# A four-layer graph attention network: half of the first MLP product moved in TensorE's list, a result moved to another buffer, the loop's seam moved

**Trace summary.** One profiled execution on the slowest core, in us unless ns is written; L12 is line 12 of the kernel. 1 busy time (PEld: TensorE's weight loads), 2 busy tenths in 40 slices (PEclk: granted clock), 3 DMA queues, 4 the chain that ended last, 5 costly groups with the idle time before them and its releaser, 6 DMA issues.

```text
span 4486.3 us, 125998 instructions
## 1 busy us (share of the span) xinstructions
PE 4020.5 (90%) x48676; PEld 3119.6 (70%) x48676; DVE 3716.9 (83%) x7308; ACT 2598.4 (58%) x4935; POOL 1009.6 (23%) x716
## 2 busy tenths in 40 slices
PE   6899998899899999999999999999999999999974
PEld 4677766777767677767677667777667777676763
DVE  5688888888888888888888888888888888888886
ACT  2556555656555656555666555665556565556552
POOL 0122212222222222212222212222122222222221
PEclk8999999999999999999999999999999999999987
DMA  2111111111111111111111111111112111111110
GB/s 73 44 42 49 56 42 46 58 41 49 53 44 47 54 41 54 51 42 51 51 39 58 46 42 57 46 45 56 41 46 58 41 50 53 44 46 53 40 48 29
DMA packets 108206, 215.97 MB, mean 48 GB/s; under 512 B 17824, under 2 KB 19616, under 8 KB 107744
## 3 DMA queue, kind: packets, MB, share of 16 engines
q1 hardware_dynamic: 93120, 158.25, 11.5%
q0 software_dynamic: 13824, 50.34, 3.4%
q10 hardware_dynamic: 800, 0.00, 0.0%
HBM read 190.58 MB, written 17.96 MB: 46 GB/s over the span
## 4 chain that ended last, share of the span: by engine, by line
PE 61%; DVE 16%; issue 10%; ACT 7%; DMA 5%; DVEq 0%; ACTq 0%; POOL 0%; SPq 0%; POOLq 0%
PE bank L1122 32%; PE bank L1203 19%; ACT tm L1056 4%; DMA f_rows<-f_dram 3%; PE bank L1231 3%; DVE tm L844 3%; PE bank L1248 3%; PE bank L1114 3%; DVE nm L850 3%; DVE regionB L830 2%; DVE regionC L837 2%; DMA f_dram<-rows 1%; ACT rows L1008 1%; DVE mx L680 1%; ACT xTB L958 1%
## 5 line engine op out<-in xcount | busy, mean ns | idle before, releaser
L1056 ACT ACTIVATE tm<-f_rows,steep 128x512 bf16<-128x512 f32 x2048 | 1291.0, 712 | 86.1 <-PE bank L1203 42.3
L1203 PE MATMUL bank<-regionC,tm 128*128 128x65 bf16 x12288 | 494.8, 203 | 187.3 <-DVE regionC L837 161.1
L1203 PEld LDWEIGHTS bank<-regionC,tm 128*128 128x128 bf16 x12288 | 463.9, 104 | 202.3 <-issue 197.0
L596 POOL TENSOR_TENSOR regionC<-regionC 128x520 bf16<-128x520 f32 x256 | 392.0, 1550 | 937.5 <-DVE regionC L837 937.5
L590 POOL TENSOR_TENSOR rstd<-ve,minus_half 128x4 f32<-128x4 f32 x128 | 142.7, 1114 | 1998.9 <-DVE ve L809 1998.9
L1203 PE MATMUL bank<-regionC,nm 128*128 128x65 bf16 x12288 | 467.2, 197 | 48.5 <-DVE nm L850 48.5
L1203 PEld LDWEIGHTS bank<-regionC,nm 128*128 128x128 bf16 x12288 | 431.5, 100 | 60.5 <-issue 32.9
L1122 PE MATMUL bank<-wx,regionA 128*128 128x256 f32 (+1 forms) x2048 | 462.5, 381 | 1.9 <-DVE wx L632 1.9
L1122 PE MATMUL bank<-regionA 128*128 128x512 f32 x1024 | 461.7, 599 | 0.0
L1203 PEld LDWEIGHTS bank<-regionB,tm 128*128 128x128 bf16 x12288 | 400.8, 97 | 50.8 <-issue 41.8
L844 DVE TENSOR_TENSOR tm<-tm,maskT 128x2048 bf16<-128x2048 bf16 x256 | 363.9, 1421 | 74.3 <-ACT tm L1056 73.7
(11 more groups left out here) (155 smaller groups left out, 7065.2 us busy)
## 6 DMA issues: line engine op xcount, KB each, us to landing
f_rows<-f_dram SPq DMA_DIRECT2D x576, 256.0 KB, 3.3
x_in<-in_x_dram POOLq DMA_DIRECT2D x32, 512.0 KB, 4.3
xB<-in_x_dram POOLq DMA_DIRECT2D x32, 512.0 KB, 4.4
out_dram<-tC POOLq DMA_DIRECT2D x32, 512.0 KB, 3.4
w<-in_L_gnn_mlp_w_dram SPq DMA_DIRECT2D x2, 512.0 KB, 6.8
regionC<-in_adj_dram SPq DMA_DIRECT2D x1, 1024.0 KB, 8.6
wx<-in_L_gnn_W_fc_dram SPq DMA_DIRECT2D x1, 1024.0 KB, 10.8
f_dram<-rows SPq DMA_DIRECT2D x64, 2.0 KB
```

Source lines behind the costliest of these rows:

```text
L596: gp.tensor_tensor(flat(x2, t), flat(x1, t), upper(x1, t), ALU.subtract).then_inc(L[l].rest2_ready.sem, 1)
L1056: act.activation(tm[tm_slot[job]][:, t, :], f1_rows[f1_slot["f1", l, h]][:, :], ACT.Relu, scale=STEEP, bias=L[l].steep[:, t, h:h + 1]).the ...
L1203: last = pe.matmul(out[:, t * n:(t + 1) * n], w[:, j, t * P:(t + 1) * P], x, start=(t == 0 and j == 0 and part == 0), stop=(t == NT - 1 an ...
```

**Starting point.**

| what | before |
|---|---|
| time, median of 3 (lowest, highest) | 4489.43 us (4486.64, 4494.09) |
| the profiled execution | 4487.84 us, span 4486.3 us |
| TensorE (PE) busy | 4020.5 us, 90% |
| VectorE (DVE) busy | 3716.9 us, 83% |
| ScalarE (ACT) busy | 2598.4 us, 58% |
| GpSimd (POOL) busy | 1009.6 us, 23% |
| mean granted TensorE clock | 0.952 of full speed |
| chain that ended last | PE 61%, DVE 16%, issue 10%, ACT 7%, DMA 5% |

**Reference program.**

```python
def _L0_gnn_ref(x, adj, ...):
    out = relu(x @ mlp1_w + mlp1_b)            # mlp1: 256 -> 512
    residual = out
    out = _gat(relu(out), None, W_fc, a_fc)    # attention 0, no mask, 512 features
    out = elu(out) + residual
    out = relu(out @ mlp2_w + mlp2_b)          # mlp2: 512 -> 256
    residual = out
    out = _gat(relu(out), adj, W_hand, a_hand) # attention 1, masked
    out = elu(out) + residual
    return relu(out)

def _gat(inp, mask, W, a):
    h = inp @ W
    e = leaky_relu((h @ a[:F])[:, :, None] + (h @ a[F:])[:, None, :], 0.2)
    return elu(softmax(where(mask, e, -9e15)) @ h)

x = layernorm(x + L0(x, adj))
x = layernorm(x + L1(x, adj))   # attention 2: 8 heads, prior, output product (wout)
x = layernorm(x + L2(x, adj))   # attention 3: 4 heads, masked
x = layernorm(x + L3(x, adj))   # attention 4: 4 heads, masked
```

**Modification.** TensorE's list is turned: it now begins at attention 3's heads, and what stood before them (`score.3`, `h.1.2`, `h.1.3`, `rows.1`) stands at its end, with every other step one iteration further behind. `xT.0` moves from behind attention 3's heads to just before `score.3`, and `mlp1.0` and `mlp1.1` move from behind attention 1's output to just before the heads; `mlp1.2` and `mlp1.3` stay. ScalarE's copies of `xT.0` now come ahead of `h.1.0`, and those of `mlp1.0` and `mlp1.1` ahead of `exps.1`. `mlp2`'s result (`o3T`) is kept in `hpA`, layer 0's quotient buffer, and no longer in `xTA`, and the waits on buffers follow. GpSimd's list begins with `load_x`, ahead of `rstd.2`, `load_res` and `rstd.4`. The deepest lag grows from 3 to 4, so that one more iteration is unrolled at either end. VectorE's list is unchanged.

```diff
     "tensor": """
-        ~~score.3 ~h.1.2 ~h.1.3 ~rows.1 ~~heads.3.0.0 ~~heads.3.1.0 ~score.1 ~~heads_n.3.0.0 ~~heads.3.2.0
...
-        ~~heads.3.3.0 ~~heads_n.3.2.1 ~~heads.3.2.1 ~~heads.3.3.1 ~~heads_n.3.3.0 ~~heads_n.3.3.1 ~~skip.0
-        xT.0 ~res.0 ~wide_out.1.0 ~res.1 ~wide_out.1.1 ~wide_out.1.2 ~wide_out.1.3 mlp1.0 mlp1.1 mlp1.2 mlp1.3
-        ~~xT.4 ~~h.4.0 ~~h.4.1 ~~h.4.2 ~~h.4.3 ~xT.2 ~skip.2 ~~rows.4 ~h.2.0 ~h.2.1 ~h.2.2 ~~score.4 ~h.2.3
...
-        ~rows.3 h.1.0 h.1.1""",
+        ~~~heads.3.0.0 ~~~heads.3.1.0 ~~score.1 ~~~heads_n.3.0.0 ~~~heads.3.2.0 ~~~heads_n.3.0.1
...
+        ~~~heads_n.3.2.1 ~~~heads.3.2.1 ~~~heads.3.3.1 ~~~heads_n.3.3.0 ~~~heads_n.3.3.1 ~~~skip.0 ~~res.0
+        ~~wide_out.1.0 ~~res.1 ~~wide_out.1.1 ~~wide_out.1.2 ~~wide_out.1.3 ~mlp1.2 ~mlp1.3 ~~~xT.4 ~~~h.4.0
...
+        ~~wout.0 ~~wout.1 ~mlp2.0 ~mlp2.1 ~~xT.3 ~~h.3.0 ~~h.3.1 ~~h.3.2 ~~h.3.3 ~~rows.3 ~h.1.0 ~h.1.1 xT.0
+        ~~score.3 ~h.1.2 ~h.1.3 ~rows.1 mlp1.0 mlp1.1""",
     "scalar": """
-        ~h.1.0 ~h.1.1 ~~exps.3 ~h.1.2 ~h.1.3 ~~step.3.0 ~~step.3.1 ~rows.1 ~~step.3.2 ~~step.3.3 ~exps.1
-        ~~elu.3.0 ~~elu.3.1 xT.0 ~elu.1.0 ~elu.1.1 mlp1.0 mlp1.1 ~~xT.4 ~~h.4.0 mlp1.2 ~~h.4.1 ~~h.4.2 mlp1.3
+        xT.0 ~h.1.0 ~h.1.1 ~~exps.3 ~h.1.2 ~h.1.3 ~~step.3.0 ~~step.3.1 ~rows.1 ~~step.3.2 ~~step.3.3 mlp1.0
+        mlp1.1 ~exps.1 ~~elu.3.0 ~~elu.3.1 ~elu.1.0 ~elu.1.1 ~~xT.4 ~~h.4.0 mlp1.2 ~~h.4.1 ~~h.4.2 mlp1.3
     "gpsimd": """
-        load_x ~~rest2.3.0 ~~rest2.3.1 ~~rest2.3.2 ~~rest2.3.3 ~~~store_y ~~rstd.3 ~rstd.1 ~~rest2.4.0 ~~rest2.4.1
-        ~~rest2.4.2 ~~rest2.4.3 ~rest2.2.0 ~rest2.2.1 ~rest2.2.2 ~rest2.2.3 pT_sum.0 pT_sum.1 pT_sum.2 ~rstd.2
-        load_res ~~rstd.4""",
+        load_x ~~rstd.2 ~load_res ~~~rstd.4 ~~rest2.3.0 ~~rest2.3.1 ~~rest2.3.2 ~~rest2.3.3 ~~~store_y
+        ~~rstd.3 ~rstd.1 ~~rest2.4.0 ~~rest2.4.1 ~~rest2.4.2 ~~rest2.4.3 ~rest2.2.0 ~rest2.2.1 ~rest2.2.2
+        ~rest2.2.3 pT_sum.0 pT_sum.1 pT_sum.2""",
...
-        A.o3T = A.xT
+        A.o3T = A.hp[:, :, :].rearrange("p t d -> p (t d)").rearrange("p (k n) -> p k n", k=KD)
...
@@ GpSimd, pT_sum, k == 0, from the second graph on
                             gp.wait_ge(L[0].sum2.sem, L[0].sum2.upto(r, 0))
+                            gp.wait_ge(product_done["res",].sem, product_done["res",].upto(r, 0))
@@ VectorE, divide, c == 0
                         dve.wait_ge(rden_ready.sem, rden_ready.upto(r, 1))
+                        if follows(r):
+                            dve.wait_ge(product_done["res",].sem, product_done["res",].upto(r, 0))
@@ ScalarE
                 def xT(r, l):
-                    if l == 0:
-                        if follows(r):
-                            act.wait_ge(product_done["res",].sem, product_done["res",].upto(r, 0))
                     if follows(r):
-                        before = product_done[{0: ("h", 1), 2: ("wout",), 3: ("h", 4), 4: ("h", 3)}[l]]
+                        before = product_done[{0: ("mlp1",), 2: ("wout",), 3: ("h", 4), 4: ("h", 3)}[l]]
...
                 def mlp2(r, c):
+                    if c == 0 and follows(r):
+                        act.wait_ge(product_done["h", 1].sem, product_done["h", 1].upto(r, 0))
+                        act.wait_ge(product_done["res",].sem, product_done["res",].upto(r, 0))
```

More of the change, by code:

```diff
@@ L34 @@
     "sync": """
-        ~~f1.3.0 ~~f1.3.1 ~~f1.3.2 ~~f1.3.3 ~fw.1 ~f1.1.0 ~~fw.4 ~~f1.4.0 ~~f1.4.1
-        ~~f1.4.2 ~fw.2 ~~f1.4.3 ~f1.2.0 fw.0 ~f1.2.1 ~f1.2.2 f1.0.0 ~f1.2.3 ~f1.2.4 ~f1.2.5 ~f1.2.6 ~f1.2.7
-        ~fw.3""",
+        ~~f1.3.0 ~~f1.3.1 ~~f1.3.2 ~~f1.3.3 ~fw.1 ~f1.1.0 ~~fw.4 ~~f1.4.0 ~~f1.4.1 ~~f1.4.2 ~fw.2 ~~f1.4.3
+        ~f1.2.0 fw.0 ~f1.2.1 ~f1.2.2 f1.0.0 ~f1.2.3 ~f1.2.4 ~f1.2.5 ~f1.2.6 ~f1.2.7 ~fw.3""",
     "tensor": """
-        ~~score.3 ~h.1.2 ~h.1.3 ~rows.1 ~~heads.3.0.0 ~~heads.3.1.0 ~score.1 ~~heads_n.3.0.0 ~~heads.3.2.0
@@ L40 @@
-        ~~heads_n.3.0.1 ~~heads_n.3.1.0 ~~heads_n.3.1.1 ~~heads.3.0.1 ~~heads.3.1.1 ~~heads_n.3.2.0
-        ~~heads.3.3.0 ~~heads_n.3.2.1 ~~heads.3.2.1 ~~heads.3.3.1 ~~heads_n.3.3.0 ~~heads_n.3.3.1 ~~skip.0
-        xT.0 ~res.0 ~wide_out.1.0 ~res.1 ~wide_out.1.1 ~wide_out.1.2 ~wide_out.1.3 mlp1.0 mlp1.1 mlp1.2 mlp1.3
-        ~~xT.4 ~~h.4.0 ~~h.4.1 ~~h.4.2 ~~h.4.3 ~xT.2 ~skip.2 ~~rows.4 ~h.2.0 ~h.2.1 ~h.2.2 ~~score.4 ~h.2.3
-        h.0.0 ~rows.2 h.0.1 h.0.2 ~score.2 h.0.3 ~~heads_n.4.0.0 rows.0 ~~heads.4.0.0 ~~heads_n.4.0.1
@@ L45 @@
[L45 to L49, removed]
@@ L50 @@
-        wide_out.0.2 wide_out.0.3 ~oT skip.3 ~wout.0 ~wout.1 mlp2.0 mlp2.1 ~xT.3 ~h.3.0 ~h.3.1 ~h.3.2 ~h.3.3
-        ~rows.3 h.1.0 h.1.1""",
+        ~~~heads.3.0.0 ~~~heads.3.1.0 ~~score.1 ~~~heads_n.3.0.0 ~~~heads.3.2.0 ~~~heads_n.3.0.1
+        ~~~heads_n.3.1.0 ~~~heads_n.3.1.1 ~~~heads.3.0.1 ~~~heads.3.1.1 ~~~heads_n.3.2.0 ~~~heads.3.3.0
+        ~~~heads_n.3.2.1 ~~~heads.3.2.1 ~~~heads.3.3.1 ~~~heads_n.3.3.0 ~~~heads_n.3.3.1 ~~~skip.0 ~~res.0
+        ~~wide_out.1.0 ~~res.1 ~~wide_out.1.1 ~~wide_out.1.2 ~~wide_out.1.3 ~mlp1.2 ~mlp1.3 ~~~xT.4 ~~~h.4.0
@@ new lines @@
+        ~~~h.4.1 ~~~h.4.2 ~~~h.4.3 ~~xT.2 ~~skip.2 ~~~rows.4 ~~h.2.0 ~~h.2.1 ~~h.2.2 ~~~score.4 ~~h.2.3 ~h.0.0
+        ~~rows.2 ~h.0.1 ~h.0.2 ~~score.2 ~h.0.3 ~~~heads_n.4.0.0 ~rows.0 ~~~heads.4.0.0 ~~~heads_n.4.0.1
+        ~~~heads.4.1.0 ~~~heads.4.0.1 ~~~heads_n.4.1.0 ~~~heads.4.1.1 ~~~heads.4.2.0 ~~~heads.4.2.1
+        ~~~heads_n.4.1.1 ~~~heads_n.4.2.0 ~~~heads.4.3.0 ~~~heads_n.4.2.1 ~~~heads.4.3.1 ~score.0 ~~all_v.0
+        ~~all_v.1 ~~~heads_n.4.3.0 ~~~~skip.4 ~~~heads_n.4.3.1 ~~heads.2.0.0 ~~heads.2.0.1 ~~heads.2.1.0
@@ L52 @@
+        ~~all_v.2 ~~all_v.3 ~~heads.2.2.0 ~~heads.2.1.1 ~~heads.2.2.1 ~~heads.2.3.0 ~den ~wide_out.0.0
+        ~~heads.2.3.1 ~~heads.2.4.0 ~~heads.2.5.0 ~~heads.2.4.1 ~wide_out.0.1 ~~skip.1 ~~heads.2.6.0
+        ~~heads.2.5.1 ~~heads.2.6.1 ~~heads.2.7.0 ~~heads.2.7.1 ~wide_out.0.2 ~wide_out.0.3 ~~oT ~skip.3
+        ~~wout.0 ~~wout.1 ~mlp2.0 ~mlp2.1 ~~xT.3 ~~h.3.0 ~~h.3.1 ~~h.3.2 ~~h.3.3 ~~rows.3 ~h.1.0 ~h.1.1 xT.0
+        ~~score.3 ~h.1.2 ~h.1.3 ~rows.1 mlp1.0 mlp1.1""",
     "vector": """
```

**Forecast.** It took the kernel, where the change acts, as bound by a chain from TensorE through layer 3's scores and VectorE's unbroken stretch to its norm. 0.9 + 0.5 = 1.4 us, times 28 = 39 us, gave 4450 us, range 4420 to 4484.

**After the run.** About level: a run takes 0.42% more time than it did.

The changed kernel took 4513.6 us (median of 7 runs, 4504.41 to 4518.03), the kernel before beside it 4494.09 us: a ratio of 1.0042, 95% interval 1.003 to 1.0054, about 19 us slower. Forecast were 4450 us and a gain.

The account below looks back on a forecast made before the run.

Parts of the forecast that it names:

- a hole priced at nothing: Half of mlp1 (3.5 us) fills the 4.35 us hole ahead of the heads; it reopens before the transposes, nearly no gain kept.
- The two terms of the sum: Per iteration, 0.9 us from the seam leaving the score's path plus 0.5 us of TensorE's lag behind layer 3's norm: 1.4 us.
- the seam's leaving the score product's way: At layer 3's score: 1.88 us issue time gone, xT.0's about 1.0 us instead; score and VectorE's stretch 0.9 us sooner.
- The other term: At the transposes behind layer 3's norm: the 0.5 us by which TensorE lags that norm is won.
- overfill the hole at the heads by 1 us: Mlp1's half and the seam, 5.4 us, overfill the hole before the heads by about 1 us, which TensorE makes good later.
- The factor of 28: The 1.4 us gain an iteration was multiplied by 28 loop iterations, giving 39 us.
- The rival that was named: Issue time stays on the path, xT.0 and its copies delay the score 0.9 us, 28 times: 4515 us; slower given 0.08.

**Why the prediction was wrong.**

**The outcome and its main cause.** The change has one part that gains and two that cost, and they were separated in time. Turning TensorE's list alone, which moves the loop's seam, made the kernel faster (ratio 0.9941, about 26 us). Adding `xT.0` ahead of the score, with ScalarE's copies, the new buffer and GpSimd's new order, gave back about 17 us (0.9979). Adding `mlp1.0` and `mlp1.1` ahead of the heads cost about 28 us more (1.0042). So the main cause is that half of mlp1 was moved. It took work from TensorE just ahead of `xT.4`, where a hole of 2.87 us opened; in 20 of the 24 iterations read from the trace TensorE's clock was low behind the hole (granted 0.62 in one of them), over `xT.4` and `h.4`, which are on the path to attention 4's scores, and `h.4` took 5.09 us on average and not 3.87. With that half of mlp1 put back, `xT.4` started within 0.2 us of the same time and `h.4` took 3.87 us in all 24.

**The step that failed: a hole priced at nothing.** The prediction saw that the hole would open again before `xT.4`, and counted it as neither gain nor loss, with the work behind it at its old durations. A hole's price lies in what runs right behind it. At the heads the low clock cost nothing that counts: with the list turned alone the hole there grew to 5.60 us, the first 64 head matmuls took 3.70 us, and `xT.4` still came 1.8 us sooner, as the heads wait for VectorE anyway. At `xT.4` the same clock delays everything behind: `xT.4` began 1.0 us sooner than before and `xT.2`, behind `h.4`, 0.3 us later. Computing `mlp1.3` twice in the hole, with the order unchanged, left 1.16 us of it, and `h.4` was back at 3.87 us in all 24 iterations. That shows that the idle time, and not the order, made `h.4` slow. The Trainium skill (TensorE: Matmul & The Clock Gate, What's actually happening) says that the throttled clock is the default and that activity releases it; by that rule less work ahead of `h.4` can slow `h.4`, and the traces agree, with 5.09 us against 3.87.

**What the clock cost an iteration.** The changed kernel's own trace shows it. In the 4 iterations of 24 in which `h.4` kept the full clock the period was 134.35 us on average; in the 17 in which it didn't, and nothing else was slow, it was 136.01. That is 1.7 us an iteration. The kernel before had 135.75. So where the clock stayed up the change won 1.4 us, which is the size that was forecast for an iteration; 4 iterations are few, and that the agreement is this close is in part luck, since `xT.4` came 1.0 us sooner than before and not 1.4, as the next paragraph shows.

**The two terms of the sum.** Predicted was 0.9 us from the seam's leaving the score product's way, and "VectorE's whole stretch with it". The score came 1.1 us sooner (19.2 against 20.3 us), since `xT.0` cost 0.65 us there and not 1.0. But `norm.3`, the layer norm at the end of VectorE's stretch, came only 0.6 us sooner. It isn't that the stretch can't follow: with the list turned alone both the score and the norm came 1.8 us sooner. It is that ScalarE now copies `xT.0` before attention 1's features and attention 3's exponentials, so VectorE's `products.3`, with which its stretch begins, came only 0.5 us sooner; with those copies behind the exponentials it was 1.1, of which 0.8 reached the norm. The other term, 0.5 us by which TensorE lagged behind the norm, was right: the lag shrank by 0.4 us. So `xT.4` came 1.0 us sooner in place of 1.4. The prediction also had the moved work overfill the hole at the heads by 1 us; it didn't, and 2.66 us of the hole were left in the iteration shown.

**VectorE against GpSimd.** VectorE's first masking of attention 3's weights came 1.7 us sooner and now lay on GpSimd's work on the same attention (GpSimd busy from 2252.59 to 2255.63 us, the masking from 2252.66) and took 2.06 us and not 1.23. In the kernel before, GpSimd had just ended (2237.08 to 2239.14) when the masking began at 2239.17. On average the masking and the operation behind it took 1.0 us longer than before, against 1.2 us by which the idle time ahead of them shrank. With the list turned alone, where GpSimd's operation always began before the masking, the masking took 1.09 us more than what was left of GpSimd's operation, in all 24 iterations (from 1.30 us with 0.22 left to 1.90 with 0.81 left). The Trainium skill (SBUF — State Buffer, Who interferes with whom) says that VectorE and GpSimd contend for a shared pair of ports; the masking that waits for GpSimd's operation to end fits that.

**The factor of 28.** The prediction multiplied by the looped iterations and so counted the unrolled ones at nothing. They have no seam to lose, and took 133.1 to 133.8 us before. There the moves are pure cost: 135.7 to 137.9 us after, with the score 0.8 us later and `h.4` at 5.4 to 5.5 us in place of 3.8 to 3.9. The first five periods hold 11.5 of the 21.7 us by which the changed trace is behind at its last graph, and the 24 looped ones compared only 5.0.

**The rival that was named.** That the issue time would stay on the path and `xT.0` be pure delay, for 4515 us, hit the number (4513.6) by luck and not the mechanism. The issue time did leave, and the turned list alone gained 0.6%.

**What stays open.** The total doesn't show the clock's price by itself. With `mlp1.3` computed twice the kernel took 4501.68 us (1.0039, as the changed one), since 0.9 of the 1.2 us gained went in a slower DMA read of attention 4's score rows, ahead of ScalarE's first step on them. The price above is a comparison of iterations within traces, and why 4 of 24 kept the full clock behind the same hole isn't known. The new buffer for mlp2's result and GpSimd's order weren't tried apart from `xT.0`'s place.

**What to carry to other kernels.**

Before filling a hole with work from elsewhere, ask what stands behind the place that the work leaves: here a hole ahead of work that waits for another engine anyway was free, low clock included, and a hole ahead of work on the path cost that work's durations as well. A cost at a loop's seam is worth moving into such a free hole, and it must be counted for looped iterations only, while the cost of moved work is paid in the unrolled ones too. When two changes of opposite sign come together, time each alone. When a trace has fast and slow iterations of the same loop, compare their periods: that prices the slow step without another run.

**What the runs showed of the hardware.**

- Behind a hole of 2.87 us on TensorE, `h.4` took 4.6 to 5.9 us in 20 of 24 iterations and 3.87 in 4; over one slow stretch the granted clock was 0.62, over one fast stretch 1.00. A hole of 1.16 us left it at 3.87 in all 24.
- The loop's seam cost the score product 1.88 us of issue time, and `h.1.2` behind it ran slow in 17 of 24 iterations (3.62 us in one, 2.01 in all 24 with the seam elsewhere). The Trainium skill (Runtime: NRT & Kernel Launch, Instruction fetch mechanics) says that a taken branch to code that isn't at hand stalls until it is fetched; the 27 waits of the kernel before fit.
- While a GpSimd `tensor_tensor` that had begun sooner was still running, a VectorE `tensor_tensor` (bf16, 128x2048) took the rest of that operation and 1.09 us, and 1.23 us where none ran.
- A single packet of the instruction queue, about 1 us long, that started 3.6 to 4.1 us behind `rows.4` (ScalarE's copy of attention 4's score rows, which DMAs then write to DRAM and read back), in the 256 KB reads of the score rows, went with a read 1 to 1.5 us longer. Over all eight kernels (31 graphs each) there are 72 such graphs, and in all of them ScalarE's first step came 6.08 us or more behind `rows.4`. In 14 graphs a packet fell into the read but sooner, at 2.6 to 2.9 us, and the step came after 5.3 to 6.0. Of the other 162 one was over 5.8 us (5.97, with no packet). There were 2 such graphs in the kernel before, 15 with the list turned alone and 22 with `mlp1.3` twice, so this can take back a gain that has nothing to do with it. That the packet causes the slow read was not tested by itself.
